# h by a 16-bit DMA transpose in the loop, with x's transpose and some copies of ScalarE in another order

### What does this kernel compute?

```python
def fake_quant(x):                      # along the last dim
    s = max(jnp.max(jnp.abs(x), -1, keepdims=True) / 127.0, 1e-8)
    return jnp.clip(jnp.round(x / s), -127, 127) * s

w = L0_cond_weight[itok_B_1_14]         # an adapter (1024 x 1024) for each batch entry
y = jnp.einsum('bij,bkj->bik', x, w)    # in nearly full float32
h = layernorm(y) * gamma + beta
h = einsum('bti,oi->bto', fake_quant(h), fake_quant(w1)) + b1
g = gelu(h)
o = einsum('bti,oi->bto', fake_quant(g), fake_quant(w3)) + b3
return x + o
```

### What does the change do?

In the loop h is no longer transposed by TensorE. ScalarE rounds it, adds the negative magic number and writes the result as bf16 into the first half of the row (pack_h), and starts a transposing DMA from its own queue straight into q_t (send_h). Normalised rows go to a second buffer (y_first), so that y can be written sooner. ScalarE's copies of g's transpose and of y stand at other places in its order. VectorE transposes x first in a period. GpSimd's shift is made once a period outside of normalisers. In the tail x + b3 goes from VectorE to GpSimd, and x_res + b3 of the second tile is done later. TensorE's wait for the copy of y is split by token tile.

```diff
+
+            return rows.bitcast(BF16)[:, 0:D]
+        def normed_rows(b):
+
+            return rows_of(b) if isinstance(b, int) and b in (0, 1, LAST) else y_first
...
+                pool.tensor_tensor(minus_mean[:], mean_var[:, :, 0:1].rearrange("p t o -> p (t o)"), minus_one[:],
+                                   ALU.mult).then_inc(minus_mean_ready, 1)
                 normalisers(b, slice(0, TT))
+                pool.wait_ge(minus_mean_ready, b + 1)
+                pool.wait_ge(rstd_ready, b + 1)
+                pool.tensor_tensor(shift[:], minus_mean[:], rstd[:], ALU.mult).then_inc(shift_ready, 1)
...
+
+            def residual_last(t):
+                pool.tensor_tensor(x_last[:, t], x_last[:, t], b3_row, ALU.add).then_inc(x_last_ready, 1)
+
+            def finish_last(t):
+                pool.wait_ge(last_o_scaled, KH * (t + 1))
+                pool.wait_ge(x_b3_ready, TT * f + t + 1)
+                pool.tensor_tensor(o[:, t, :], o[:, t, :], x_res[:, t, :], ALU.add).then_inc(out_ready, 1)
+
+            pool.wait_ge(x_last_loaded, 16)
+            residual_last(0)
             pool.wait_ge(mean_var_ready, TT * LAST + 1)
             pool.wait_ge(normed, TT * LAST)
             normalisers(LAST, slice(0, 1))
+
+            pool.wait_ge(h_ready, TT * LAST + 1)
+            residual_last(1)
             pool.wait_ge(mean_var_ready, TT * LAST + 2)
             normalisers(LAST + 1, slice(1, 2))
             add_b1(f, 0)
             add_b1(f, 1)
             pool.wait_ge(ffn1_scaled, KH * (TT * LAST + 1))
             pool.tensor_tensor(a_last[:, 0], a_last[:, 0], b1_row, ALU.add).then_inc(ffn1_biased, 1)
-            residual(f)
-            for t in range(TT):
-                pool.wait_ge(last_o_scaled, KH * (t + 1))
-                pool.wait_ge(x_b3_ready, TT * f + t + 1)
-                pool.tensor_tensor(o[:, t, :], o[:, t, :], x_res[:, t, :], ALU.add).then_inc(out_ready, 1)
+            residual(f, (0,))
+            pool.wait_ge(last_half_biased, KH)
+            residual(f, (1,))
+            finish_last(0)
+            finish_last(1)
...
+                    elif isinstance(b, int) and b == 2:
+                        act.wait_ge(h_rounded, TT + t + 1)
                     else:
-                        wait_past(act, h_rounded, TT * (b - 1) + t + 1)
+                        wait_past(act, normed, TT * (b - 1) + t + 1)
                     act.activation(rows_of(b)[:, t, half_of(kh)], a_ps[:, t, :], ACT.Copy).then_inc(y_copied, 1)
             def normalise(b, t):
                 act.wait_ge(shift_ready, b + 1)
-                act.activation(rows_of(b)[:, t, :], rows_of(b)[:, t, :], ACT.Identity, scale=rstd[:, t:t + 1],
+                wait_past(act, h_rounded, TT * (b - 1) + t + 1)
+                act.activation(normed_rows(b)[:, t, :], rows_of(b)[:, t, :], ACT.Identity, scale=rstd[:, t:t + 1],
                                bias=shift[:, t:t + 1]).then_inc(normed, 1)
...
             def round_h(f, t):
                 act.wait_ge(h_inv_ready, TT * f + t + 1)
                 if isinstance(f, int) and f == 0:
                     act.wait_ge(first_transposed, first_piece(10, 0) + 1)
-                wait_past(act, h_transposed, TT * (f - 1) + t + 1)
-                act.activation(h_r[:, t, :], rows_of(f)[:, t, :], ACT.Identity, scale=h_inv[:, t:t + 1], bias=magic[:]
+                if isinstance(f, int) and f == 1:
+                    act.wait_ge(h_transposed, t + 1)
+                else:
+                    wait_past(act, h_t_ready[t], 16 * (f - 1))
+                act.activation(h_r[:, t, :], normed_rows(f)[:, t, :], ACT.Identity, scale=h_inv[:, t:t + 1], bias=magic[:]
                                ).then_inc(h_rounded, 1)
...
+            def pack_h(f, t):
+
+                act.wait_ge(h_rounded, TT * f + t + 1)
+                act.activation(packed(h_r[:, t, :]), h_r[:, t, :], ACT.Identity, bias=minus_magic[:]).then_inc(h_packed, 1)
+
+            def send_h(f, t):
+                act.wait_ge(h_packed, TT * (f - 1) + t + 1)
+
+                act.wait_ge(ffn2_done, KH * (TT * f - TT + t + 1))
+                act.wait_ge(act_warmed, TT * (f - 1) + t + 1)
+                act.activation(act_warm[:], magic[:], ACT.Copy).then_inc(act_warmed, 1)
+                act.dma_start_transpose(q_t[:, t], packed(h_r[:, t, :])).then_inc(h_t_ready[t], 16)
...
             def period(p):
                 both(p + 1, 0)
-                take_h(p - 1)
                 split_x(p + 1, 0)
                 both(p + 1, 1)
                 gelu(p - 1, 0)
@@ -655,19 +700,23 @@
                 split_x(p + 1, 1)
                 normalise(p, 0)
                 normalise(p, 1)
+                take_g(p - 1, 0)
                 split_w(p + 1, 2, 0)
-                take_g(p - 1, 0)
                 gelu(p - 1, 1)
                 split_w(p + 1, 2, 1)
                 round_g(p - 1, 1)
                 scale_ffn2(p - 1, 0)
                 round_h(p, 0)
+                take_g(p - 1, 1)
+                pack_h(p, 0)
                 split_w(p + 1, 3, 0)
-                take_g(p - 1, 1)
+                send_h(p, 0)
                 split_w(p + 1, 3, 1)
+                copy_y(p + 1, 0)
                 round_h(p, 1)
-                copy_y(p + 1, 0)
+                pack_h(p, 1)
                 scale_ffn2(p - 1, 1)
+                send_h(p, 1)
...
-                take_h(f)
                 copy_last(0)
                 copy_last(1)
                 round_h_last(0)
-                take(h_transposed, TT * LAST + 1, a_ps[:, 0], q_last[:, 0, 0], h_t_ready)
+                take(h_transposed, TT + 1, a_ps[:, 0], q_last[:, 0, 0], h_taken)
                 round_h_last(1)
                 gelu(f, 0)
-                take(h_transposed, TT * LAST + 2, a_ps[:, 1], q_last[:, 0, 1], h_t_ready)
+                take(h_transposed, TT + 2, a_ps[:, 1], q_last[:, 0, 1], h_taken)
                 round_g(f, 0)
                 gelu(f, 1)
                 take(g_transposed, TT * f + 1, a_ps[:, 0], q_t[:, 0], g_t_ready)
                 round_g(f, 1)
                 act.wait_ge(ffn1_biased, TT * LAST + 1)
                 act.activation(a_last[:, 0], a_last[:, 0], ACT.Gelu).then_inc(g_ready, 1)
+                take(g_transposed, TT * f + 2, t_ps[:, 0, 0], q_t[:, 1], g_t_ready)
                 for half in range(KH):
                     part = a_last[:, 1, half_of(half)]
                     act.wait_ge(last_half_biased, half + 1)
                     act.activation(part, part, ACT.Gelu).then_inc(last_half_gelu, 1)
-                take(g_transposed, TT * f + 2, t_ps[:, 0, 0], q_t[:, 1], g_t_ready)
...
             def period(p):
+                transpose_x(p + 1)
                 both(transpose_w, p + 1, 0)
                 both(low_w, p + 1, 0)
-                transpose_x(p + 1)
                 both(transpose_w, p + 1, 1)
                 rescale1(p - 1, 0)
...
-                for t in range(TT):
-                    residual_last(t)
...
-                if ch == 0 and k == 0:
-                    wait_past(pe, y_copied, UNITS * b + TT * kh)
                 for t in range(TT):
+                    if ch == 0 and k == 0:
+
+                        wait_past(pe, y_copied, UNITS * b + TT * kh - TT + t + 1)
...
             def ffn1(f, t):
+                if isinstance(f, int) and f == 0:
+                    pe.wait_ge(h_taken, 1)
+                    pe.wait_ge(wq_ready, RT)
+                else:
+                    pe.wait_ge(h_t_ready[t], 16 * f)
                 if t == 0:
-                    pe.wait_ge(h_t_ready, f + 1)
+                    wait_past(pe, ffn2_scaled, TT * f)
                 else:
...
             def period(p):
                 piece(p, 2, 0)
-                transpose_h(p - 1, 0)
-                transpose_h(p - 1, 1)
                 piece(p, 2, 1)
...
                 unit(2, 0)
-                transpose_h(f, 0)
-                transpose_h(f, 1)
                 ffn1(f, 0)
+                pe.wait_ge(h_t_ready[1], 16 * f)
                 product_half(q_t[:, 1], w_q[0], t_ps[:, 0], 0, ffn1_done)
```

More of the change, by code:

```diff
@@ L61, in adaln_ffn_kernel @@
     FIRST_BUF = (0, 1, 2, 0, 1, 2, 0, 1, 0, 1) + (0, 1) * 5
-    CONSTS = 7
+    CONSTS = 8
     LAST = B - 1
@@ L97, in adaln_ffn_kernel @@
         magic = sb("magic", [P, 1], F32)
+        minus_magic = sb("minus_magic", [P, 1], F32)
         minus_half = sb("minus_half", [P, TT], F32)
@@ L135, in adaln_ffn_kernel, with packed @@
         t_ps = psum("t_ps", [P, CH, CP, BANK])
+        def packed(rows):
+            return rows.bitcast(BF16)[:, 0:D]
         def transposed(bank, dtype):
@@ L181, in adaln_ffn_kernel @@
         h_transposed = sem("h_transposed")
-        h_t_ready = sem("h_t_ready")
+        h_taken = sem("h_taken")
+        h_packed = sem("h_packed")
+        h_t_ready = [sem(f"h_t_ready{t}") for t in range(TT)]
         ffn1_done = sem("ffn1_done")
@@ L438, in normalisers @@
             def normalisers(n, tiles):
```

(45 more changed lines are left out.)

### What did one profiled run look like?

One profiled execution on the slowest core, in us unless ns is written; L12 is line 12 of the kernel. 1 busy time (PEld: TensorE's weight loads), 2 busy tenths in 40 slices (PEclk: granted clock), 3 DMA queues, 4 the chain that ended last, 5 costly groups with the idle time before them and its releaser, 6 DMA issues.

```text
span 368.7 us, 5769 instructions
## 1 busy us (share of the span) xinstructions
PE 341.0 (92%) x1854; PEld 235.3 (64%) x1880; DVE 283.8 (77%) x344; ACT 226.8 (62%) x232; POOL 263.4 (71%) x164
## 2 busy tenths in 40 slices
PE   6899899999967999999899998999899989999975
PEld 6787788757834666666666665566566655675532
DVE  1369698899936787797779886888779767869886
ACT  2433576956976557765777467756776567635751
POOL 1402269855996789967999499968997599865841
PEclk9999999999989999999999999999999998999999
DMA  6999997797911999279953998099926990140005
GB/s 198 342 327 403 407 293 141 151 251 188 242 27 56 249 235 220 41 191 279 218 109 101 302 218 175 24 283 231 218 41 179 277 222 5 59 154 19 0 2 228
DMA packets 46203, 67.35 MB, mean 183 GB/s; under 512 B 2918, under 2 KB 37734, under 8 KB 46186
## 3 DMA queue, kind: packets, MB, share of 16 engines
q1 hardware_dynamic: 46186, 67.14, 69.5%
HBM read 58.74 MB, written 8.39 MB: 182 GB/s over the span
## 4 chain that ended last, share of the span: by engine, by line
POOL 38%; issue 20%; PE 17%; DMA 12%; DVE 7%; ACT 2%; SPq 2%; POOLq 0%; ACTq 0%
POOL x_res L474 7%; POOL o L466 6%; POOL y L458 6%; DMA w_nat<-in_L_cond_weight 5%; DMA x_res<-in_L_ffn_w 5%; PE f_ps L1134 4%; POOL a L478 4%; POOL x_lo L483 4%; POOL y L460 4%; POOL o L469 3%; PE t_ps L1134 3%; PE a_ps L1080 2%; PE a_ps L1081 2%; PE a_ps L1082 2%; DVE wq_max L861 2%
## 5 line engine op out<-in xcount | busy, mean ns | idle before, releaser
L1080 PE MATMUL a_ps<-w_hi,x_hi 128*128 128x512 f32 x256 | 107.0, 418 | 2.4 <-DVE w_lo L794 1.3
L1134 PE MATMUL f_ps<-w_q,q_t 128*128 128x512 bf16 x377 | 91.4, 390 | 10.9 <-ACT q_t L627 9.6
L1082 PE MATMUL a_ps<-w_hi,x_lo 128*128 128x512 f32 x256 | 100.2, 391 | 0.0
L1081 PE MATMUL a_ps<-w_lo,x_hi 128*128 128x512 f32 x256 | 99.9, 390 | 0.0
L1134 PEld LDWEIGHTS f_ps<-w_q,q_t 128*128 128x128 bf16 x400 | 37.9, 100 | 60.9 <-ACT q_t L627 13.5
L803 DVE STREAM_TRANSPOSE t_ps<-w_nat 128x1024 f32<-128x1024 f32 x48 | 57.5, 1239 | 10.3 <-DMA w_nat<-in_L_cond_weight 10.1
L809 DVE TENSOR_TENSOR w_lo<-t_ps,w_hi 128x1024 fp32r<-128x1024 f32 x48 | 57.1, 1219 | 9.9 <-ACT w_hi L574 9.7
L574 ACT ACTIVATE w_hi<-t_ps 128x1024 fp32r<-128x1024 f32 x48 | 48.9, 1021 | 20.6 <-DVE t_ps L803 19.7
L1080 PEld LDWEIGHTS a_ps<-w_hi,x_hi 128*128 128x128 f32 x256 | 48.2, 188 | 15.2 <-ACT y L589 3.1
L1082 PEld LDWEIGHTS a_ps<-w_hi,x_lo 128*128 128x128 f32 x256 | 48.0, 188 | 10.6
L1081 PEld LDWEIGHTS a_ps<-w_lo,x_hi 128*128 128x128 f32 x256 | 48.3, 188 | 8.9
(11 more groups left out here) (151 smaller groups left out, 499.5 us busy)
## 6 DMA issues: line engine op xcount, KB each, us to landing
w_nat<-in_L_cond_weight SPq DMA_DIRECT2D x96, 256.0 KB, 6.6
x_res<-in_x SPq DMA_DIRECT2D x7, 1024.0 KB, 7.2
out<-o SPq DMA_DIRECT2D x14, 512.0 KB, 3.0
x_nat<-in_x SPq DMA_DIRECT2D x24, 256.0 KB, 9.9
w_nat<-in_L_cond_weight SPq DMA_DIRECT2D x10, 512.0 KB, 8.7
w_q<-in_L_ffn_w SPq DMA_DIRECT2D x4, 512.0 KB, 7.2
h_r<-in_L_cond_weight SPq DMA_DIRECT2D x4, 512.0 KB, 6.3
w_scale_row<-in_L_ffn_w SPq DMA_DIRECT2D x3, 512.0 KB, 9.1
```

The costliest lines, as they stand in the source:

```text
L1080: pe.matmul(ps, hi, w_hi[:, u, c], start=begin, stop=False)
L1081: pe.matmul(ps, hi, w_lo[:, u, c], start=False, stop=False)
L1082: last = pe.matmul(ps, lo, w_hi[:, u, c], start=False, stop=end)
L1134: last = pe.matmul(ps[:, half, :], q[:, c, :], w[:, c, half_of(half)], start=c == 0, stop=c == CB - 1)
```

### How long did it take before?

| | before |
|---|---|
| time, median of 3 | 370.45 us |
| the profiled execution's own time | 370.56 us |
| span of its profile | 368.7 us |
| TensorE (PE) busy | 341.0 us, 92% |
| VectorE (DVE) busy | 283.8 us, 77% |
| GpSimd (POOL) busy | 263.4 us, 71% |
| ScalarE (ACT) busy | 226.8 us, 62% |
| share of the span that 16 DMA engines were busy | 69.5% |
| in one period, 206 to 246 us | PE 38.17, DVE 32.19, ACT 26.79, POOL 34.30 us busy; DMA share 0.78 |

### Faster or slower?

Run time went up by 2.6%.

The changed kernel takes 379.54 us (median of 10 executions, 377.58 to 381.42) against 370.18 us before in the same comparison. The ratio is 1.0262, with a 95% interval of 1.0226 to 1.0299: it is 2.6% slower. The profiled execution took 379.95 us, with a span of 378.1 us against 368.7.

The account below looks back on a forecast made before the run. TensorE was taken as near its bound in a 40 us period; 2.5 us per period (12.4 over five) plus 2 to 3 in the tail gave at best about 355; less 4 to 5 of the 15, 360 us, range 352 to 374.

Parts of the forecast that it names:

- TensorE bounds the loop, so what is taken off it is won.: Loop: TensorE near its bound in a 40 us period; 2.5 us less per period, 12.4 us over five.
- GpSimd as having little room: Loop: GpSimd, busy 34.3 us of a period, has little room left if a period falls to 37.5 us.
- The copies of g are waited for because they stand behind splits on ScalarE; moving them wins 1.3 us a period.: Loop, ScalarE: two q_t copies of g, waited for 0.90 and 0.41 us, each move ahead of their split.
- 0.88 us of transposes leave TensorE.: Loop: the 16 transposes of h, holding TensorE 0.88 us per period, go away.
- The DMA transpose just fits, or costs a microsecond or two on TensorE.: Loop: sent about 234.7, read near 241.6; against 6.6 us median loads it fits or costs 1-2 us per period.
- the 7 us that it was given: Loop: time left from sending h's first half at about 234.7 to its reading product near 241.6.
- The strongest way to the slow side: the transpose takes 11 us or more, 376 us.: Loop: w's loads delayed too, TensorE waits 3 to 4 us per period; slower by over 0.5% had chance 0.20.
- The tail.: Tail: q_t copy moved ahead of two Gelus meets a 2.68 us wait, two transposes go: 2 to 3 us gained.

### Why was the prediction wrong?

It forecast 360 us, in a range of 352 to 374; the kernel takes 379.5 us. The main cause: the DMA transpose of h's second tile is in flight with a load of w that lies on the closed chain which sets the loop's period. From its issue to VectorE's transpose of what it brings the load took 9.68 us instead of 7.62, and that period went from 40.0 to 42.2 us. Without that one transpose the kernel took 370.5 us against 369.7 before: the loss is gone. The chain runs from VectorE's rescaling of the first product of h through GpSimd's sums up to the first finished tile of the output, its store, the load of the next unit of w behind it on the sync engine's queue and VectorE's transposes of that unit back to the next rescaling.

- **"TensorE bounds the loop, so what is taken off it is won."** This is the step that failed. TensorE was busy for 38.2 of 40.0 us and had small waits only, but its 1.6 us of waits (0.90, 0.41 and 0.29) were the mark of another bound. The closed chain had no slack: GpSimd ran without a gap from the rescaling to the store (28.9 us), the load followed 1.15 us behind it, VectorE waited 1.55 us for the load, and the rescaling came right behind VectorE's transposes. Cutting it in the kernel before, by issuing the load ahead of the store, gave 361.8 us and a period of 38.4 us: 1.6 us a period less, as much as those waits. There TensorE does set the pace, with 0.3 us of waits in 38.4. The prediction did name GpSimd as having little room, but priced it only for a period of 37.5 us; it was already a link of the chain at 40.0.
- **"The copies of g are waited for because they stand behind splits on ScalarE; moving them wins 1.3 us a period."** Issuing the load ahead of the store in the kernel before, with ScalarE's order untouched, took these waits away. They had been slack against the chain, and moved copies couldn't win anything while the chain stayed.
- **"0.88 us of transposes leave TensorE."** That happened, and became wait: TensorE now waits 1.45 and 1.02 us a period for the rescaling.
- **"The DMA transpose just fits, or costs a microsecond or two on TensorE."** The first tile's, which the forecast priced, lands after 3.1 us, inside the 7 us that it was given. In the loop the second tile's takes 6.4 to 8.9 us. TensorE waits for neither. The transpose's cost was looked for at its reader, and it lay with a neighbour.
- **"The strongest way to the slow side: the transpose takes 11 us or more, 376 us."** The time of this rival was near, its mechanism half right: the load of the chain was delayed by 2.1 us, but no transpose took more than 8.9 us and TensorE, which was to wait 3 to 4 us a period for them, waited for none. That the time came near is in part luck.
- **The tail.** The forecast there was a gain of 2 to 3 us. The 2.68 us wait for the copy of g went as forecast, yet from the first product of h to the end it took 39.5 us instead of 37.2: GpSimd did a sum of x + b3 ahead of rstd, VectorE waited 3.1 us for rstd, and TensorE 2.1 and 0.7 us for h. With the sums put back where they were the profiled tail took 37.8 us, but the median of that run, 380.5 us, shows no gain. Without the second tile's transpose the tail was as slow, about 40 us, and the kernel was back at 370.5 us: what the tail loses is made up in the stretch ahead of it (38.6 us from the loop's last rescaling to the tail's first product of h, against 42.3 before the change).

The order of VectorE's work played no part: with x transposed after w again the kernel took 378.4 us. Not settled is why, with the chain cut in both, the changed kernel (365.8 us) stays behind the kernel before (361.8 us). By their profiles 4.0 us of it lie in the loop and 2.0 us ahead of it, and nothing in the tail. In the loop the first tile's transposes land after 9.1 to 9.8 us there, and TensorE waits 3.5 us in all for them; no run took this apart from the changed order of ScalarE.

### What carries over to other kernels?

An engine that is 95% busy in a loop with small waits left need not be its bound. Follow one wait back through orders and queues until it meets itself. Where no link on the way has slack, that chain is a candidate for the bound; that its links add up to the period proves nothing, and cutting one of them does. A DMA queue's order (a load behind a store that waits for the last sum) is a link like any other. Work moved to DMA should be priced at the transfers in flight with it, above all at the one that a chain hangs on, and not only at its own reader; sending it at another time moved the cost to its reader here. The cheapest gain was a change of the sync queue's order alone, the load ahead of the store in the kernel before, 2.2%.

### What did the runs show of the hardware?

A DMA transpose of 128x1024 16-bit elements (256 KB) landed 3.1 us after its issue when little else moved, 6.4 to 8.9 us beside the load of the chain, and up to 12.3 us among several loads. Its issue took 1.25 us on ScalarE's queue, and the sync engine's issue of four loads beside it 2.42 to 2.44 us instead of 1.85 in three of the four periods between the loop's rescalings; in the other one it took 1.85 us, and the load was as late. The Trainium skill says in "DMA: Bandwidth & Descriptors", section "Issuing engines are not separate DMA queues", that DMAs started by different engines run on the same 16 DMA engines and interleave; this case agrees, with the load at 9.68 us beside a transpose sent from another queue and at 7.85 us without it.

By bytes the transposes were dearer than the loads. The page after gives 3.15 MB in 5.0% of 16 engines' span, 18.9 us of all engines or 167 GB/s while busy, and the sync queue's transfers 67.14 MB in 69.5%, 262.8 us or 255 GB/s: 1.5 times the time per byte. That is 1.6 us of all 16 engines for one transpose, near the 2.06 us that the load lost. The figure mixes two cases: a first tile's transpose alone took 41.4% of a stretch of 3.3 us, 1.4 us, and a second tile's beside loads 25.4% of 7.1 us, 1.8 us. The Trainium skill, "Advanced Engine Details and Errata", section "X-Bar Transpose (TRN2)", has such transposes as fast as regular DMAs. For this one, from SBUF to SBUF in packets of about 250 bytes (3.15 MB in 12,672 packets), the measurement differs, and it decides: even alone it moved 0.26 MB in those 1.4 us, about 190 GB/s.
